# Residual rows: copied to the output inside DRAM and completed by accumulating stores, in an attention and int4 feed-forward layer

## What was changed

The own rows are no longer loaded into `xr`, except those of the last tile. During the quantising, GpSimd issues after every chunk two copies from the own tokens to the output, DRAM to DRAM, 15 in all. VectorE's `w` step adds bank and bias into `xr`; from the third tile on it waits for the store that last used the buffer. The store adds to what lies in DRAM (`accum_op=ALU.add`), after the copies of its group of eight (seven in the second) have landed. The last tile keeps load, bias addition and plain store; its load is issued after the other stores.

```diff
--- before.py
+++ after.py
@@ -294,7 +294,7 @@
     d_wk = [[sem(f"d_wk{h}{i}") for i in range(4)] for h in range(2)]
     d_x = [sem(f"d_x{i}") for i in range(6)]
     d_ker = [sem(f"d_ker{i}") for i in range(4)]
-    d_xr = [sem(f"d_xr{i}") for i in range(2)]
+    d_xr, d_pre = sem("d_xr"), [sem(f"d_pre{i}") for i in range(2)]
     d_out = [sem(f"d_out{i}") for i in range(2)]
     d_last, d_pt = sem("d_last"), sem("d_pt")
     d_xt = [sem(f"d_xt{i}") for i in range(TILES_TURNED, NT)]
@@ -689,9 +689,16 @@
                 v.tensor_copy(out=pxt(i), in_=ps_x[:, :]).then_inc(v_pt, 1)
             elif kind == "w":
                 v.wait_ge(t_w[j], i + 1)
-                v.wait_ge(g_b, i + 1)
-                at = xr[i % 2][:, j * 512:(j + 1) * 512]
-                v.tensor_tensor(out=at, in0=ps_o[j][:, :], in1=at, op=ALU.add).then_inc(v_o[j], 1)
+                half = slice(j * 512, (j + 1) * 512)
+                at, plus = xr[i % 2][:, half], biasb[:, half]
+                if i == NQ - 1:
+                    v.wait_ge(g_b, 1)
+                    plus = at
+                elif i >= 2:
+                    v.wait_ge(d_out[i % 2], 16 * (i // 2))
+                else:
+                    v.wait_ge(d_bias, 16)
+                v.tensor_tensor(out=at, in0=ps_o[j][:, :], in1=plus, op=ALU.add).then_inc(v_o[j], 1)
             elif kind == "sc":
                 v.wait_ge(d_ker[i // 2], 16)
                 v.reduce_max(gcol[:, i:i + 1], wk32[i], axis=AX.X,
@@ -783,18 +790,13 @@
 
 
     def gpsimd_program(g):
-        def rest_in(f):
-            if f >= 2:
-                g.wait_ge(d_out[f % 2], 16 * (f // 2))
-            g.dma_start(out=xr[f % 2][:, :],
-                        in_=d["xown"][f * 128:(f + 1) * 128, :]).then_inc(d_xr[f % 2], 16)
-
-        def add_bias(f):
-            if f == 0:
-                g.wait_ge(d_bias, 16)
-            g.wait_ge(d_xr[f % 2], 16 * (f // 2 + 1))
-            g.tensor_tensor(out=xr[f % 2][:, :], in0=xr[f % 2][:, :], in1=biasb[:, :],
-                            op=ALU.add).then_inc(g_b, 1)
+        def rows_of(f):
+            return slice(f * 128, (f + 1) * 128)
+
+        def tokens_out(f):
+
+            g.dma_start(out=out_h[rows_of(f), :], in_=d["xown"][rows_of(f), :]).then_inc(
+                d_pre[f // 8], 16)
 
         def normalise(n):
             L, u, h = LN_ORDER[n], n // 2, n % 2
@@ -828,8 +830,6 @@
                 for h in range(2):
                     g.dma_start(out=chunks(wv_sb[:, :])[:, 4 * h:4 * h + 4, :],
                                 in_=rows("wvT", 4 * h, 4, C)).then_inc(d_wv, 16)
-        rest_in(0)
-        rest_in(1)
         g.wait_ge(v_gs, 3)
         for i in range(NCH):
             g.tensor_scalar(out=wk32[i], in0=wk32[i], scalar1=iscol[:, 0:1], scalar2=MAGIC,
@@ -840,18 +840,23 @@
             g.wait_ge(g_q2, i + 1)
             g.tensor_scalar(out=wk32[i], in0=wk32[i], scalar1=-MAGIC, scalar2=scol[:, 0:1],
                             op0=ALU.add, op1=ALU.mult).then_inc(g_q3, 1)
-        add_bias(0)
-        for f in range(NQ):
-            if f + 1 < NQ:
-                for h in range(2):
-                    g.wait_ge(v_o[h], f + 1)
-                g.dma_start(out=out_h[f * 128:(f + 1) * 128, :],
-                            in_=xr[f % 2][:, :]).then_inc(d_out[f % 2], 16)
-                add_bias(f + 1)
-            if f + 2 < NQ:
-                rest_in(f + 2)
-        for i in range(2):
-            g.wait_ge(d_out[i], 16 * (NQ // 2 - i))
+            for f in range(2 * i, min(2 * i + 2, NQ - 1)):
+                tokens_out(f)
+        last = NQ - 1
+        for f in range(last):
+            for h in range(2):
+                g.wait_ge(v_o[h], f + 1)
+            if f % 8 == 0:
+                g.wait_ge(d_pre[f // 8], 16 * min(8, last - f))
+            g.dma_start(out=out_h[rows_of(f), :], in_=xr[f % 2][:, :],
+                        accum_op=ALU.add).then_inc(d_out[f % 2], 16)
+
+        g.wait_ge(d_out[last % 2], 16 * (last // 2))
+        g.dma_start(out=xr[last % 2][:, :], in_=d["xown"][rows_of(last), :]).then_inc(d_xr, 16)
+        g.wait_ge(d_xr, 16)
+        g.tensor_tensor(out=xr[last % 2][:, :], in0=xr[last % 2][:, :], in1=biasb[:, :],
+                        op=ALU.add).then_inc(g_b, 1)
+        g.wait_ge(d_out[0], 16 * (NQ // 2))
 
     block = es.enter_context(nc.Block())
     block.tensor(tensor_program)
```

## What the kernel has to compute

```python
x = L0_attn_x                                   # (4, 4096, 1024) float32
xn = layernorm(x)
q, k, v = xn @ Wq, xn @ Wk, xn @ Wv
attn = softmax(causal(q @ k.T / 32)) @ v        # per batch
w = simulate_quantize_int4(kernel)              # one scale for the whole matrix: max|kernel| / 7
ffn = xn @ w + bias + (xn @ a) @ b
return x + attn + ffn
```

## The kernel as it stood

| | before |
|---|---|
| time, median of 3 (range) | 497.43 us (494.87 to 497.92) |
| profiled execution, its time | 497.01 us |
| its span on the slowest core | 495.5 us (cores 486.5 to 495.5) |
| TensorE busy | 463.0 us, 93% |
| VectorE, ScalarE, GpSimd busy | 207.1, 138.8 and 112.0 us |
| chain that ended last | TensorE 75%, DMA 9%, GpSimd 9%, issue 3%, VectorE 2% |
| mean granted TensorE clock, core by core | 0.986 to 0.993 of full speed |
| GpSimd's DMA queue | 22.68 MB in 9,312 packets, 19.9% of 16 engines' span |

### One profiled run, no edit

How to read it: one execution, slowest core, us unless ns; L and a number is a source line. 1 busy time by engine, 2 the same in 40 slices (tenths; PEclk the granted TensorE clock), 3 DMA queues, 4 the chain that set the end, 5 groups by cost and what they waited for, 6 DMA issues and landing times.

```text
span 495.5 us, 7522 instructions; the slowest of 8 cores (486.5 to 495.5 us)
## 1 busy us (share of the span) xinstructions
PE 463.0 (93%) x2355; PEld 221.7 (45%) x2355; DVE 207.1 (42%) x419; ACT 138.8 (28%) x317; POOL 112.0 (23%) x104
## 2 busy tenths in 40 slices
PE   5699898999998978599999999999999999999997
PEld 1244784544443423244444444444444444444443
DVE  3025977786778434355442332301036141423111
ACT  4012676644541001123232322201232231222001
POOL 6210220117991523222002002022002000110220
PEclk9989999999999989979999999999999999999999
DMA  7998499950125777956219815152105131341621
GB/s 65 135 161 248 171 274 337 190 178 3 21 23 127 152 201 204 260 182 180 97 23 210 139 30 143 24 147 64 44 2 127 29 64 32 72 115 17 133 86 42
DMA packets 70886, 58.85 MB, mean 119 GB/s; under 512 B 57376, under 2 KB 61600, under 8 KB 70080
## 3 DMA queue, kind: packets, MB, share of 16 engines
q1 hardware_dynamic: 61536, 35.70, 29.8%
q0 software_dynamic: 9312, 22.68, 19.9%
HBM read 42.76 MB, written 8.39 MB: 103 GB/s over the span
## 4 chain that ended last, share of the span: by engine, by line
PE 75%; DMA 9%; POOL 9%; issue 3%; DVE 2%; ACT 1%; SPq 0%; POOLq 0%; DVEq 0%; ACTq 0%
PE bank L485 20%; PE bank L448 19%; PE bank L435 11%; PE bank L509 9%; PE bank L517 8%; PE bank L354 5%; DMA xn<-wk 3%; POOL xn L838 3%; DMA xr<-xown 2%; DMA out<-xr 2%; POOL xn L841 2%; POOL xn L835 2%; DMA xs<-xall 1%; PE bank L407 1%; POOL xr L796 1%
## 5 line engine op out<-in xcount | busy, mean ns | idle before, releaser
L448 PE MATMUL bank<-xnT,qT 128*128 128x512 bf16 (+1 forms) x528 | 116.7, 369 | 1.6 <-ACT qT L558 0.8
L644 DVE TENSOR_REDUCE negm<-bank 128x1 f32<-128x512 f32 (+1 forms) x72 | 47.3, 660 | 118.0 <-PE bank L448 96.8
L485 PE MATMUL bank<-xn,xs 128*128 128x512 bf16 x400 | 91.1, 379 | 0.0
L568 ACT ACTIVATE pr<-bank,negm 128x512 bf16<-128x512 f32 (+1 forms) x72 | 47.8, 664 | 133.9 <-DVE negm L644 130.9
L448 PEld LDWEIGHTS bank<-xnT,qT 128*128 128x128 bf16 x528 | 51.2, 98 | 59.2 <-issue 3.3
L509 PE MATMUL bank<-weff,xnT 128*128 128x512 bf16 x256 | 62.2, 388 | 12.2 <-DVE xr L694 10.8
L848 POOL DMA_DIRECT2D out<-xr x15 | 8.3, 554 | 241.2 <-DVE xr L694 241.2
L435 PE MATMUL bank<-xnT,m_sb 128*128 128x512 bf16 (+1 forms) x320 | 58.0, 336 | 2.3 <-ACT xnT L550 1.9
L485 PEld LDWEIGHTS bank<-xn,xs 128*128 128x128 bf16 x400 | 39.1, 98 | 46.4
L694 DVE TENSOR_TENSOR xr<-bank,xr 128x512 f32<-128x512 f32 x32 | 22.0, 690 | 57.2 <-PE bank L517 50.0
L509 PEld LDWEIGHTS bank<-weff,xnT 128*128 128x128 bf16 x256 | 24.9, 99 | 43.9 <-issue 16.1
(11 more groups left out here) (72 smaller groups left out, 357.0 us busy)
## 6 DMA issues: line engine op xcount, KB each, us to landing
xs<-xall SPq DMA_DIRECT2D x22, 512.0 KB, 6.1
xr<-xown POOLq DMA_DIRECT2D x16, 512.0 KB, 4.6
out<-xr POOLq DMA_DIRECT2D x15, 512.0 KB, 4.1
xnT<-xall SPq DMA_DIRECT2D x10, 512.0 KB, 9.2
xn<-wker SPq DMA_DIRECT2D x4, 1024.0 KB, 14.4
xn<-wq POOLq DMA_DIRECT2D x8, 256.0 KB, 11.0
xn<-wk POOLq DMA_DIRECT2D x8, 256.0 KB, 14.1
wv_sb<-wvT POOLq DMA_DIRECT2D x2, 1024.0 KB, 17.0
```

What stands on the lines that cost most here:

```text
L448: mm = t.matmul(ps_s[n % 2][:, 0:w], q_of(p)[:, cc * 512 + (p % 4) * 128:cc * 512 + (p % 4 + 1) * 128], tokens_T[:, b, cc, 0:w], start=(cc ...
L485: mm = t.matmul(ps_px[h][:, :], prob[:, k * 128:(k + 1) * 128], xn[:, L * C + h * 512:L * C + (h + 1) * 512], start=(L == 0), stop=(last a ...
L568: s.activation(out=pr[n % 8][:, 0:w], in_=ps_s[n % 2][:, 0:w], func=AF.Exp, bias=negm[p % 2][:, b:b + 1], scale=1.0, accum_out=lsum[p % 2] ...
L644: v.reduce_max(negm[p % 2][:, b:b + 1], ps_s[n % 2][:, 0:w], axis=AX.X, negate=True).then_inc(v_mx, 1)
```

## Measured

Run time went up by 3.4%.

| | before | after |
|---|---|---|
| median | 497.68 us (4 runs) | 513.2 us (4 runs; 511.66 to 516.82) |
| ratio to before, 95% interval | | 1.0338 (1.0304 to 1.0373) |
| spans of the eight cores | 486.5 to 495.5 us, mean 491.2 | 497.0 to 511.7 us, mean 504.2 |
| GpSimd's DMA queue, time of its packets | 19.9% of 495.5 us = 98.6 us of 16 engines | 26.1% of 511.7 us = 133.6 us |

The change made the kernel 3.4% slower. (Executions in which the chip lowered the clock of a die are left out of every ratio, and where no others exist, only the cores at full clock are read.)

The account below looks back on a forecast made before the run. It took TensorE to bound the kernel from 152 us on. From 497.4 us it added 8 us for issuing copies, subtracted 8 us of waits and 2 us of clock: 495.4, about 495 us, range 486 to 505.

Parts of the forecast that it names:

- 8 us of GpSimd for issuing the copies: Before the last quantised chunk: 14 of 15 copies issued at about 0.57 us of GpSimd each, 8.0 us in all.
- The delay of the weight: From quantising through the weight to the first product, no slack: issuing copies starts the first product 8 us later.
- The regained waits: TensorE's waits for the copy out of a bank, 10.8 us: 8 us taken as regained, since VectorE works in order.
- 2 us of clock: TensorE's granted clock, lowered by stalls to 0.83 and 0.80 in two stretches: 2 us taken as regained.
- The prediction's assumption that the stores would not be a large cost: Accumulating stores, longer than plain ones by an unknown amount, stay in VectorE's chain; 8 us of waits still come back.
- The rival it named: Accumulating stores over 14 us keep VectorE waiting; nothing regained, 8 us of issues stay: 505 us; slower by over 1%: 0.26.
- the first product follows the weight with no slack: After quantising: the chain runs to the weight, then to the first product, with no slack, so a delay passes on whole.
- TensorE hardly waits: After the regained stretch: TensorE hardly waits, and the last tile's load and bias have some microseconds to spare.

## Afterwards

### Why the prediction was wrong

The prediction said 495 us, somewhat faster, with a range of 486 to 505 us; the kernel took 513.2 us, 1.0338 of before.

1. **The step that failed: the copies were priced by their issues and not by their bytes.** The sum held 8 us of GpSimd for issuing the copies between DRAM and DRAM, and nothing for the traffic. With the copies cut to 16 of 1,024 columns, the same issues gave 1.0005 of the time before; with the full copies it is 1.0338. The main cause of the slowdown is therefore the copies' traffic: the packets of 15 copies of 512 KB took 34 to 39 us of all 16 DMA engines, issued two per quantised chunk, every 5 us or so. On the slowest core they landed after 9.9 us in the median and 20.7 us at the end, at about 171 us. The first token load behind the quantising, issued at 153 us, took 19.0 us, where on all cores it had taken 3.4 to 4.9 us before; the first transpose held SyncE's queue for 13.07 us, and the second load went out only behind it. VectorE's list is in order, so its copies out of TensorE's banks waited with its statistics, and the stretch from the finished weight to the store of tile 7 grew from 108.8 to 118.7 us in the mean of the cores. Core by core it grew with that load: 112.5 us where the load took 8.9 us, 125.9 us where it took 24.1 us. With one copy per chunk, and the other seven after tile 7, the copies landed in 3.7 us and the token loads in 5.3 us, and that stretch was back at its old length (108.4 us).

2. **The idle window was no free room.** The DMA engines were idle for most of the quantising before (share 0.01 and 0.23 in two stretches of the slowest core), but two copies per chunk filled it: their packets took at least 2 x 2.3 = 4.6 us of all engines in every 5 us. And the engines were not free behind it, where token loads and transposes follow at once. Putting half the copies later in a burst only moved the stall: TensorE then stood still for 18.8 us at 260 us, waiting for a transpose.

3. **The delay of the weight was mis-sized: 2.2 us, not 8.** GpSimd did spend 0.53 us on each issue, but the quantising itself grew by 4.2 us only (34.9 to 39.1 us on every core). GpSimd's eight clamping operations took 10.6 us in place of 13.7 us, since for the last three chunks VectorE's addition of the chunk before now ran beside the two issues and not beside the clamping. With the copies and their issues left out the eight took 13.6 us again. The last addition to the weight, 3.29 us before, took 1.23 us: GpSimd's bias addition, which ran beside it before, is gone from there. The Trainium skill, "SBUF — State Buffer", section "Who interferes with whom", says that a VectorE instruction with two SBUF inputs contends with a GpSimd instruction that reads SBUF. The 3.29 and 1.23 us agree with that.

4. **The regained waits were mis-sized too.** The prediction gave back 8 us of TensorE's waits and 2 us of clock. With the copies left out and the accumulating stores kept, the stretch from the weight to the store of tile 7 shortened only by 2.7 us, from 108.8 to 106.1 us, and the time was 0.9954 of before. On the slowest core TensorE then still waited 4.8 us for VectorE's copy out of a bank, and 7.7 us for a step of ScalarE (0.3 us before): both stood behind statistics that waited for token loads of 8 to 11 us. So, with the load of the own rows and the bias addition out of the way, TensorE waited for the token loads instead. The accumulating stores spare the DMA engines nothing: without the copies GpSimd's queue took 99.2 us of the 16 engines, against 98.6 us with loads and plain stores. The prediction's assumption that the stores would not be a large cost held where they stood alone.

5. **The rival it named was the smaller one.** For a slower end it looked at accumulating stores of over 14 us. They landed after 5.9 us in the median and 12.9 us at most. With plain stores in their place, and the copies kept, the time was still 1.0192 of before; the stores add the remaining 1.5% on top of the copies, though with the copies left out the kernel was no slower than before (0.9954). That they do so because each takes the engines 1.4 us longer while loads are already late is likely, but no run shows it by itself.

6. **What held:** that the first product follows the weight with no slack (0.23 us behind it on every core, before and after), and that TensorE hardly waits between the stores of tiles 7 and 13 (204.1 us before and after).

What stays open: how much of the loss is TensorE's lowered clock (0.57 and 0.70 in two stretches of the slowest core) and how much its idle time, and why the backlog of copies lasted longer on some cores than on others, which spreads the cores (497.0 to 511.7 us, against 486.5 to 495.5). Nor do the runs separate whether the copies fill the DMA engines themselves or the DRAM behind them, to which all eight cores copy at the same time. Transposes from SBUF to SBUF came late too (19.5 us), so a late transfer need not touch DRAM itself.

### What to carry to other kernels

Price a transfer that is moved into an idle stretch by the time its packets take on all DMA engines, against the length of the stretch and against what is issued right behind it, not by its issue. That time grows where transfers meet: 24.8 us for these 15 copies one at a time, 38.8 us two at a time (means of eight cores). A copy between DRAM and DRAM followed by an accumulating store is not cheaper for the DMA engines than a load and a plain store: here the copies' packets took 34 to 39 us of all engines on top, and the stores alone took as much as the loads and plain stores that they replaced. A queue that holds a stalled transpose (13.07 us here) also holds the loads behind it, so one backlog is paid twice.

### What the runs showed of the hardware

- A copy of 512 KB between two contiguous places in DRAM went as 16 packets of 32 KB, where a load of the same size makes 128 packets of 4 KB. With the copy cut into rows of 4 KB, a token load beside it still took 17.7 us in the mean of eight cores, against 18.0 us.
- The Trainium skill, "DMA: Bandwidth & Descriptors", section "Queues, rings and completion order", says that each DMA engine takes turns between queues packet by packet. If its packets are those that the profile counts, that rule alone does not give the load's 18 us, since smaller packets brought the load no gain here. Whether they are, no run shows.
- Accumulating into DRAM costs an issue of 0.86 us on GpSimd, against 0.54 us for a plain store, and 1.4 to 1.8 us more of all DMA engines per 512 KB.
- The queues' bytes on the page were the same before and after (22.68 MB), since a copy is counted once; the written bytes (8.39 to 16.25 MB) and the share of the engines (19.9% to 26.1%) show the extra work.
